# Four narrow products on the four column quarters of TensorE's array

The projections to C and B and the router's logits, until now four products added up in one accumulator, become four products into four quarters of the accumulator's partitions; the product that reads the copied result adds the quarters, and B gets one more product for that.

## The chip, the core and the metric

The kernel runs on one core of a Trainium2 chip. A core has TensorE (PE in the profile; its weight loads are PEld), VectorE (DVE), ScalarE (ACT), GpSimd (POOL) and SyncE (SP), which here only issues DMAs. Each engine works through its own instruction list in order; semaphores tie the lists together. The metric is the device time of one execution in microseconds.

## What is computed

A selective scan over 4096 tokens of 512 channels, with its residual, and behind it a mixture of eight experts, each token going to its best two. Cut to what matters here:

```python
x_dbl = jnp.einsum('bld,ed->ble', x, x_proj_w)       # 512 channels -> 128 + 16 + 16
delta_r = x_dbl[..., :DT_RANK]                        # 128, the rank of the time step
B = x_dbl[..., DT_RANK:DT_RANK + D_STATE]             # 16 states
C = x_dbl[..., DT_RANK + D_STATE:]                    # 16 states
delta = softplus(jnp.einsum('blr,dr->bld', delta_r, dt_proj_w) + dt_proj_b)
h = dA_t * h + dBu_t                                  # 16 states a channel, along time
y_t = jnp.einsum('bdn,bn->bd', h, C_t)
...
logits = jnp.einsum('gsd,de->gse', router_input, router_logits)   # 512 channels -> 8 experts
_, choices = jax.lax.approx_max_k(logits32, k=k)
gate_out = ragged_dot(sorted_xs, w_gate); act = gelu(gate) * up; ragged_dot(act, linear)
```

Everything is float32. Three of these sums run over 512 channels and have few outputs: C and B together 32 for each token, the logits 8.

## The kernel before

The tokens are cut into 8 chunks of 512. A chunk's scan is 64 steps: 16 states times 4 blocks of 128 channels. In each step POOL makes the drive (`drive`, L605), ACT the decay (`decay`, L801), DVE runs the scan (`scan`, L959), PE transposes one block of h (`transpose_h`, L1197) five steps later, and DVE adds its product with C to the output (`accumulate`, L975) one step after that. In the first chunks ACT and PE take part of these sums (`scale`, `add_up`).

Beside the steps stand three other kinds of work, each at fixed steps of a chunk, named by constants:

- the **prologue** of the next chunk: transposes of the normed rows, the projection to the rank (`project_rank`, steps 37 to 40), to C and B (`project_cb`, steps 42 to 45, one of the four products a step, L1164), then the time step (`time_rank`, L1186, from step 44; ACT's softplus behind it at L784 to L793), and C turned to tokens on partitions (`transpose_c`, L1179, step 47). ACT takes C and B out of PSUM at step 46 (`copy_cb`, L769); SP stores B in DRAM (`store_b`) and reads each row of it back on all partitions (`spread_b`) for POOL's drive.
- the **epilogue** of the chunk before: norm, transposes, logits (`logits`, steps 19 to 22, one product a step, L1226; for the second chunk two steps of two, for the last chunk all four at once), ACT's copy (L837), the turn to tokens (`transpose_logits`, L1234), and DVE's routing (`route`, `weights`, `places`, `table`), which ends in the rows being sent to DRAM in the experts' order.
- the **experts**, 71 tiles of 128 rows. A tile is 8 pieces of gate and up (`gate_up`, L1261), one transpose of rows (L1249) and four products down (`down`, L1274). In the scan's time 8 tiles a chunk are spread over the steps by a planner: `room(s)` says how many product passes step s has left beside its other work, and the pieces fill that. The rest of the tiles follows behind the scan. Their weights come by DMA when PE has ended an earlier tile.

PE's list is thus written step by step: transposes of h, epilogue, prologue, pieces. Eight PSUM banks hold the accumulators; four of them are a ring whose turns are planned ahead (`take_turn`).

A float32 product with 512 moving columns stands in PE's trace as two records, since the engine passes over it twice; a transpose stands as one. In PE's trace `128*32` after the tiles' names is the shape in which the array is used: rows times columns.

The start (`head`) is written out by hand: projections, `time_rank`, the first row of B spread by a product (`spread_first`, L1172), and on ACT, in this order, the copy of C and B, the first softplus, the copy of that row (L878), the next softplus and the first decays.

Of the kernel before, what the change touches and what calls it, by code (L numbers as in the profile page):

```python
# [12 lines left out]
P = 128  # L13
# [5 lines left out]
def selective_scan_moe_kernel(nc, x, A_log, D, x_proj_T, dt_proj_T, dt_bias, router_logits,  # L19
# [34 lines left out]

    ctx = ExitStack()
    with ctx:
# [3 lines left out]
        def sem(name):  # L60
# [16 lines left out]
        wr = sb("wr", [P, KB, E])  # L77
        escale = sb("escale", [P, E])
        iota_e = sb("iota_e", [P, E])
        region_of = sb("region_of", [P, E])  # L80
        pad_rows = sb("pad_rows", [P, ROW])
        pid = sb("pid", [P, 1])
# [8 lines left out]
        cb = sb("cb", [2 * NS, CH])  # L91
# [3 lines left out]
        lgT = zabs[0:E, 0]  # L95
# [73 lines left out]
            "pads_placed added tag_ready mean_ready mean2_ready down_half").split()}  # L169
# [18 lines left out]
        EPI = dict(ac_st=3, sp_x1=33, gp_r=14, ac_n=12, gp_rms=15, gp_tag=16, pe_x2=14, ac_x2=15, pe_lgT=19,  # L188
                   ac_lgT=23, pe_lg=24, dv_route=25, ac_ex=26, pe_rank=26, dv_place=28, dv_table=30, gp_rows=35, per=1)

        EPI_FIRST = dict(ac_st=3, sp_x1=33, gp_r=13, ac_n=10, gp_rms=14, gp_tag=15, pe_x2=11, ac_x2=12, pe_lgT=14,
# [5 lines left out]
        PE_RK, AC_RK, PE_CB, AC_CB, PE_CT, AC_CT, SP_B = 37, 41, 42, 46, 47, 48, 47  # L197
# [35 lines left out]
        def room(s):  # L233
# [5 lines left out]
            passes -= 1 * (s - at["pe_x2"] in range(TB)) + 2 * (s - at["pe_lgT"] in range(KB)) + 1.5 * (s == at["pe_rank"])  # L239
            passes -= 1 * (s in range(PE_U, PE_U + 2 * KB, 2)) + 2 * (s - PE_RK in range(KB)) + 2 * (s - PE_CB in range(KB))  # L240
# [100 lines left out]
        def take_turn(st, until, *what):  # L341
# [7 lines left out]
                                                                     ("b", 0), ("z", 0, 2), ("z", 0, 3), ("ct", 0)]  # L349
        for i, what in enumerate(head):  # L350
            take_turn(i - 2 * UNITS, i - 2 * UNITS, *what)
        for st in range(STEPS):
# [15 lines left out]
            if c is not None:  # L368
# [5 lines left out]
                for what, first, last in (("rk", PE_RK, AC_RK), ("cb", PE_CB, AC_CB), ("ct", PE_CT, AC_CT)):  # L374
                    if s == first:
                        take_turn(st, st - s + last, what, c)
# [65 lines left out]
        def _(sp):  # L442
# [116 lines left out]
        def _(gp):  # L559
# [84 lines left out]
            gp.memset(before[:], 1.0)  # L644
            gp.memset(pad_rows[:], 0.0)
# [22 lines left out]
            for st in range(STEPS):  # L668
# [3 lines left out]
                if c is not None:  # L672
# [6 lines left out]
                    if s in range(at["gp_rows"], at["gp_rows"] + TB * TOP_K):  # L679
                        send_rows(c, s - at["gp_rows"])  # L680
                    if c == LAST and s == at["gp_rows"] + TB * TOP_K:
                        gp.wait_ge(S["pad_ready"], 1)
                        for e in range(E):
# [19 lines left out]
        def _(ac):  # L703
# [130 lines left out]
            def copy_lgT(c):  # L834
                full(ac, "lgT", c)
                ac.wait_ge(S["delta_ready"], min(c + 2, NC) * KB)
                nc.scalar.copy(lgT, ring_bank("lgT", c)[0:E, :]).then_inc(free("lgT", c), 1)  # L837
# [40 lines left out]
            nc.scalar.copy(brep[:, 0], ring_bank("b", 0)[:]).then_inc(free("b", 0), 1)  # L878
            softplus_1(0, 1)
# [8 lines left out]
            for ahead in range(STEPS + AC_AHEAD):  # L888
# [28 lines left out]
                if c is not None:  # L917
# [11 lines left out]
                    if s == AC_CB:  # L929
                        copy_cb(c)  # L930
                    if s == AC_CT:
# [7 lines left out]
        def _(dv):  # L939
# [147 lines left out]
            for k in range(KB):  # L1087
                V.tensor_scalar(d_diag[:, k], ident[:], d_skip[:, k:k + 1], None, ALU.mult).then_inc(S["d_diag"], 1)
            for k in range(KB):
                V.tensor_scalar(wr[:, k], wr[:, k], rscale[:, k:k + 1], float(DM) ** -0.5, ALU.mult,  # L1090
# [31 lines left out]
        def _(pe):  # L1122
# [38 lines left out]
            def project_cb(c, k):  # L1161
                if k == 0:
                    begin("cb", c)
                last = nc.tensor.matmul(ring_bank("cb", c)[0:2 * NS, :], wcb[:, k, :], u[:, k, :], start=k == 0, stop=k == KB - 1)  # L1164
                if k == KB - 1:
# [208 lines left out]
```

## Time and profile before

| | |
|---|---|
| median of 3 runs | 1459.66 us (1457.64 to 1460.01) |
| the profiled execution | 1456.64 us, span from first to last instruction 1454.9 us |
| mean granted TensorE clock | 0.967 |
| PE busy | 1312.9 us, 90% of the span |
| DVE busy | 1037.4 us, 71% |
| POOL busy | 994.1 us, 68% |
| ACT busy | 948.4 us, 65% |
| mean DMA rate | 229 GB/s |

A busy share is an average over stretches with different limits: DVE has almost nothing to do after the scan, at about 1140 us. So the stretches are read one by one. A PE record lasts from its issue to the modelled end of its pass, and the next starts before that end; the chain of waits gives each PE group the time by which it moves the next one on, and that is the cost used here. Times in the views count from the span's start.

### The profile page before, as it was taken

How to read it: one execution, taken by the hardware profiler on the slowest of the kernel's cores; microseconds unless marked ns; L12 is line 12 of the kernel's file. 1: busy time of each engine (PE TensorE's matmuls, PEld its weight loads, DVE VectorE, ACT ScalarE, POOL GpSimd, SP SyncE). 2: the span in 40 equal slices, each digit the busy share in tenths (PEclk: the TensorE clock that was granted, in tenths of full speed). 3: DMA queues.
4: the chain of work that ended last, by engine and by line, in shares of the span. 5: the costliest groups of instructions: out<-in, count | busy, mean ns of one | idle time of the engine just before them, and what ended most of it. 6: DMA issues, size and time to landing. Idle time of an engine off the chain costs nothing.

```text
span 1454.9 us, 25693 instructions
## 1 busy us (share of the span) xinstructions
PE 1312.9 (90%) x8302; PEld 988.8 (68%) x8302; DVE 1037.4 (71%) x1425; ACT 948.4 (65%) x1615; POOL 994.1 (68%) x888
## 2 busy tenths in 40 slices
PE   4688799668999999999999999999988989999996
PEld 2345455336777688768776877687767768788884
DVE  2998898898999998999999989999995200000000
ACT  4778868855796779577966796778556334344342
POOL 4987979877987998799879987998681511111111
PEclk9799799888999999999999999999999999999998
DMA  3112130235786879688878887878877899999994
GB/s 113 44 36 74 37 114 28 87 139 191 234 279 224 307 250 282 222 297 262 277 238 291 264 259 255 282 233 273 289 250 264 274 367 327 337 344 328 337 331 119
DMA packets 153477, 333.04 MB, mean 229 GB/s; under 512 B 32448, under 2 KB 32960, under 8 KB 153344
## 3 DMA queue, kind: packets, MB, share of 16 engines
q1 hardware_dynamic: 137280, 293.31, 58.4%
q0 software_dynamic: 16064, 38.09, 11.3%
q8 instruction: 66, 1.08, 0.3%
q14 instruction: 67, 0.55, 0.1%
HBM read 284.36 MB, written 47.00 MB: 228 GB/s over the span
## 4 chain that ended last, share of the span: by engine, by line
PE 52%; DVE 12%; POOL 10%; issue 9%; ACT 9%; DMA 5%; SPq 2%; DVEq 0%; POOLq 0%; ACTq 0%
PE bank L1261 25%; PE bank L1274 11%; POOL dbu L605 8%; PE bank L1197 7%; DVE h L959 4%; DVE x L975 3%; DMA w_down<-expert_weights 3%; PE bank L1226 2%; PE bank L1164 2%; PE bank L1157 2%; ACT bank L801 2%; PE bank L1186 1%; PE bank L1249 1%; DMA brep<-b_rows 1%; ACT rows L825 1%
## 5 line engine op out<-in xcount | busy, mean ns | idle before, releaser
L605 POOL TENSOR_TENSOR dbu<-du,brep 128x512 f32<-128x512 f32 x512 | 671.8, 1496 | 66.7 <-DVE h L959 49.6
L959 DVE TENSOR_TENSOR_SCAN h<-bank,state,dbu 128x512 f32<-128x512 f32 x512 | 648.1, 1275 | 44.2 <-ACT bank L801 43.6
L1261 PEld LDWEIGHTS bank<-xT,w_gu 128*128 128x128 f32 x4544 | 537.5, 193 | 68.2 <-issue 58.3
L1261 PE MATMUL bank<-xT,w_gu 128*128 128x128 f32 x4544 | 557.1, 277 | 13.9 <-ACT u L832 9.0
L801 ACT ACTIVATE bank<-delta,a_neg 128x512 f32<-128x512 f32 x512 | 350.0, 687 | 255.0 <-DVE h L959 253.6
L1197 PEld LDWEIGHTS bank<-ident,h 128*128 128x128 f32 x2048 | 246.9, 146 | 212.2 <-issue 79.5
L1197 PE MATMUL bank<-ident,h 128*128 128x128 f32 x2048 | 325.0, 285 | 72.5 <-DVE x L975 47.8
L975 DVE SCALAR_TENSOR_TENSOR x<-bank,ct,x 128x512 f32<-128x512 f32 x440 | 321.3, 730 | 18.7 <-PE bank L1197 16.8
L634 POOL DMA_INDIRECT out<-ysb,aux x71 | 112.3, 1582 | 260.1 <-ACT ysb L862 207.0
L1071 DVE TENSOR_TENSOR act<-act,bank 128x512 f32<-128x512 f32 x71 | 48.5, 683 | 285.8 <-PE bank L1261 285.0
L1274 PE MATMUL bank<-w_down,act 128*128 128x512 f32 x432 | 208.0, 597 | 7.8 <-DMA w_down<-expert_weights 7.0
L1274 PEld LDWEIGHTS bank<-w_down,act 128*128 128x128 f32 x432 | 72.9, 191 | 58.5 <-issue 53.4
L862 ACT ACTIVATE ysb<-bank,aux 128x512 f32<-128x512 f32 x71 | 48.3, 680 | 90.4 <-PE bank L1274 79.7
L850 ACT ACT_TABLE_LOAD x71 | 91.1, 1283 | 1.3
L856 ACT ACT_TABLE_LOAD x71 | 91.1, 1283 | 1.2
L589 POOL DMA_INDIRECT sorted_rows<-rows,slot x64 | 64.3, 1004 | 38.4 <-DVE slot L1028 28.2
L1207 PE MATMUL bank<-xt,ident 128*128 128x512 f32 x144 | 81.5, 650 | 0.0
L847 ACT COPY xT<-bank 128x512 f32<-128x512 f32 x71 | 41.3, 581 | 58.5 <-PE bank L1249 58.5
L854 ACT ACTIVATE act<-bank 128x512 f32<-128x512 f32 x71 | 42.4, 597 | 45.9 <-PE bank L1261 45.4
L1274 PE MATMUL bank<-delta,act 128*128 128x512 f32 x136 | 62.2, 593 | 0.0
L815 ACT ACTIVATE xt<-bank,ct 128x512 f32<-128x512 f32 x72 | 48.4, 673 | 7.9 <-PE bank L1197 7.8
L1249 PE MATMUL bank<-ident,xt 128*128 128x128 f32 x284 | 43.4, 276 | 2.9 <-DMA xt<-sorted_rows 2.9
(148 smaller groups left out, 997.0 us busy)
## 6 DMA issues: line engine op xcount, KB each, us to landing
w_gu<-expert_weights SPq DMA_DIRECT2D x71, 2048.0 KB, 9.4
w_down<-expert_weights SPq DMA_DIRECT2D x108, 512.0 KB
brep<-b_rows SPq DMA_DIRECT2D x127, 256.0 KB, 6.3
xt<-sorted_rows SPq DMA_DIRECT2D x71, 256.0 KB, 6.7
delta<-expert_weights SPq DMA_DIRECT2D x34, 512.0 KB, 8.5
x_in<-x SPq DMA_DIRECT2D x8, 1024.0 KB, 6.4
out<-x SPq DMA_DIRECT2D x8, 1024.0 KB, 13.7
aux<-sorted_rows SPq DMA_DIRECT2D x142, 0.5 KB, 5.8
```

The costliest lines, as they stand in the source:

```text
L589: gp.indirect_dma_start(out=sorted_rows, out_offset=bass.IndirectOffsetOnAxis(ap=slot[:, k // TOP_K, k % TOP_K:k % TOP_K + 1], axis=0), in ...
L605: gp.tensor_tensor(dbu[:, st % BR], du[:, c % 2, k], brep[:, m % BRR], ALU.mult).then_inc(S["dbu_ready"], 1)
L634: gp.indirect_dma_start(out=out, out_offset=bass.IndirectOffsetOnAxis(ap=aux[:, g % AUXR, 0:1].bitcast(I32), axis=0), in_=ysb[:, g % 2], i ...
L801: nc.scalar.activation(da[st % DAR][:], delta[:, c % 2, k], ACT.Exp, scale=a_neg[:, k, n:n + 1])\
L850: nc.scalar.preload_act_table_set("gelu_apprx_tanh_and_others")
L856: nc.scalar.preload_act_table_set("natural_log_exp_and_others")
L959: V.tensor_tensor_scan(h[:, m % HG, k], da[st % DAR][:], dbu[:, st % BR], state[:, n, k:k + 1], ALU.mult, ALU.add).then_inc(S["scan_done"], 1)
L975: V.scalar_tensor_tensor(x1[:, c % 2, t], hT[q % HTR][:], ct[:, c % 2, t, n:n + 1], x1[:, c % 2, t], ALU.mult, ALU.add).then_inc(S["acc_do ...
L1197: last = nc.tensor.transpose(hT[q % HTR][:, k * P:(k + 1) * P], h[:, m % HG, k, t * P:(t + 1) * P], ident[:])
L1207: last = nc.tensor.matmul(ring_bank("y", c, t)[:], ident[:], xt[:, t], start=n == 0, stop=n == states(c) - 1)
L1261: last = nc.tensor.matmul(ring_bank(what, g)[:, j * P:(j + 1) * P], w_gu[:, g % 2, k, half * H + j * P:half * H + (j + 1) * P], xT[:, g % ...
L1274: last = nc.tensor.matmul(ring_bank("o", g)[:], act[:, g % 2, k, :], down_w[b][:, k, :], start=k == 0, stop=k == KB - 1)
```

## The change

The four products of `project_cb` no longer add up in one accumulator of 32 partitions. The k-th writes partitions 32k to 32k + 31 of the same bank, that is the k-th column quarter of the array. All four are issued in one step. ACT copies all 128 partitions. `adder` is a constant of 128 rows and 32 columns, with a one where the row's number modulo 32 is the column's: a product with it adds the four quarters. C, which was transposed from 16 rows, is now made by products of the copied block with `adder`, four with 128 rows and 16 moving columns; the logits likewise. B needs a product of its own with 512 moving columns (`add_b`), and a copy of its own (`copy_b`) into a place lent from `pad_rows`, from which it is stored. The logits' weights get zero columns up to 32 (`wr_q`).

```diff
-        EPI = dict(..., pe_lgT=19, ac_lgT=23, ...
+        EPI = dict(..., pe_lgT=22, ac_lgT=23, ...
-        EPI_FIRST = dict(..., pe_lgT=14, ac_lgT=16, ...
+        EPI_FIRST = dict(..., pe_lgT=15, ac_lgT=16, ...
-        PE_RK, AC_RK, PE_CB, AC_CB, PE_CT, AC_CT, SP_B = 37, 41, 42, 46, 47, 48, 47
+        PE_RK, AC_RK, PE_CB, AC_CB, PE_BS, AC_BS, PE_CT, AC_CT, SP_B = 37, 41, 42, 43, 44, 45, 47, 48, 47
...
-            passes -= 1 * (s - at["pe_x2"] in range(TB)) + 2 * (s - at["pe_lgT"] in range(KB)) + 1.5 * (s == at["pe_rank"])
-            passes -= 1 * (s in range(PE_U, PE_U + 2 * KB, 2)) + 2 * (s - PE_RK in range(KB)) + 2 * (s - PE_CB in range(KB))
+            passes -= 1 * (s - at["pe_x2"] in range(TB)) + 2 * (s == at["pe_lgT"]) + 1.5 * (s == at["pe_rank"])
+            passes -= 1 * (s in range(PE_U, PE_U + 2 * KB, 2)) + 2 * (s - PE_RK in range(KB)) + 2 * (s in (PE_CB, PE_BS))
...
             def store_b(c):
-                taken_away(sp, "cb", c)
-                sp.dma_start(b_rows[c * NS:(c + 1) * NS, :], cb[NS:2 * NS, :]).then_inc(S["b_stored"], 16)
+                taken_away(sp, "bs", c)
+                sp.dma_start(b_rows[c * NS:(c + 1) * NS, :], b_row).then_inc(S["b_stored"], 16)
...
             gp.memset(before[:], 1.0)
+            gp.memset(wr_q[:], 0.0).then_inc(S["filled"], 1)
             gp.memset(pad_rows[:], 0.0)
...
             def copy_cb(c):
                 full(ac, "cb", c)
+                if c >= 1:
+                    full(ac, "ct", c - 1)
+                nc.scalar.copy(cb[:], ring_bank("cb", c)[:]).then_inc(free("cb", c), 1)
+
+            def copy_b(c):
+                full(ac, "bs", c)
+                if c == 0:
+                    ac.wait_ge(S["rows_out"], 16)
+                    ac.wait_ge(S["x1_stored"], 16)
                 wait(ac, "b_stored", c * 16)
-                nc.scalar.copy(cb[:], ring_bank("cb", c)[0:2 * NS, :]).then_inc(free("cb", c), 1)
+                nc.scalar.copy(b_row, ring_bank("bs", c)[0:NS, :]).then_inc(free("bs", c), 1)
...
             nc.scalar.copy(brep[:, 0], ring_bank("b", 0)[:]).then_inc(free("b", 0), 1)
+            copy_b(0)
             softplus_1(0, 1)
...
+            V.tensor_reduce(adder[:], ident[:].rearrange("p (j m) -> p m j", m=Q), axis=AX_X, op=ALU.add).then_inc(S["adder_ready"], 1)
...
+            def project_cb(c):
+                to = begin("cb", c)
+                for k in range(KB):
+                    last = nc.tensor.matmul(to[k * Q:(k + 1) * Q, :], wcb[:, k, :], u[:, k, :], start=True, stop=True)
+                ended(last, "cb", c)
+
+            def add_b(c):
+                taken_away(pe, "cb", c)
+                to = begin("bs", c)
+                ended(nc.tensor.matmul(to[0:NS, :], adder[:, NS:2 * NS], cb[:], start=True, stop=True), "bs", c)
...
-                    last = nc.tensor.transpose(to[:, t * NS:(t + 1) * NS], cb[0:NS, t * P:(t + 1) * P], ident[0:NS, 0:NS])
+                    last = nc.tensor.matmul(to[:, t * NS:(t + 1) * NS], cb[:, t * P:(t + 1) * P], adder[:, 0:NS], start=True, stop=True)
...
+            def logits(c):
+                to = begin("lgT", c)
+                for t in range(TB):
+                    taken_away(pe, "x2", c, t)
+                for k in range(KB):
+                    last = nc.tensor.matmul(to[k * Q:(k + 1) * Q, :], wr_q[:, k, :], x2T[:, :, k, :], start=True, stop=True)
+                ended(last, "lgT", c)
...
-                    last = nc.tensor.transpose(to[:, t * E:(t + 1) * E], lgT[:, t * P:(t + 1) * P], ident[0:E, 0:E])
+                    last = nc.tensor.matmul(to[:, t * E:(t + 1) * E], lgT[:, t * P:(t + 1) * P], adder[:, 0:E], start=True, stop=True)
```

What this does to the order of two engines is shown at one place each: the prologue inside the sixth stretch of 64 steps, which lies at 640 us in the trace of before. First PE, before, from step 42 on; `h` are the transposes, `u,wcb` the products for C and B, `dr,wdt` the time step:

```order
L1164 MATMUL bank<-u,wcb 32x512 [waits ring_free1]
L1197 MATMUL bank<-ident,h 128x128 [waits acc_done]
L1197 MATMUL bank<-ident,h 128x128 x3
L1164 MATMUL bank<-u,wcb 32x512
L1261 MATMUL bank<-xT,w_gu 128x128 x4
L1197 MATMUL bank<-ident,h 128x128 [waits acc_done]
L1197 MATMUL bank<-ident,h 128x128 x3
L1164 MATMUL bank<-u,wcb 32x512
L1186 MATMUL bank<-dr,wdt 128x512 [waits ring_free2,ring_free3]
L1197 MATMUL bank<-ident,h 128x128 [waits acc_done,scan_done]
L1197 MATMUL bank<-ident,h 128x128 x3
L1164 MATMUL bank<-u,wcb 32x512
```

The same place of the changed program (other line numbers, the same names; `cb,adder` is `add_b`):

```order
L1194 MATMUL bank<-u,wcb 32x512 [waits ring_free1]
L1194 MATMUL bank<-u,wcb 32x512 x3
L1294 MATMUL bank<-xT,w_gu 128x128 x4
L1231 MATMUL bank<-ident,h 128x128 [waits acc_done]
L1231 MATMUL bank<-ident,h 128x128 x3
L1294 MATMUL bank<-xT,w_gu 128x128 x4
L1282 MATMUL bank<-ident,xt 128x128 [waits ring_free2,xt_in1]
L1282 MATMUL bank<-ident,xt 128x128 x3
L1231 MATMUL bank<-ident,h 128x128 [waits acc_done]
L1231 MATMUL bank<-ident,h 128x128 x3
L1200 MATMUL bank<-cb,adder 16x512 [waits ring_free3,ring_free1]
L1220 MATMUL bank<-dr,wdt 128x512 [waits ring_free1,ring_free3]
```

The four products stand together, the pieces of the experts fill steps 43 and 45, and the product for B stands ahead of the first time step. Now ACT at the same place, before; `bank<-delta,a_neg` is a decay, `zabs<-bank,bdt` the first function of the softplus:

```order
L801 ACTIVATE bank<-delta,a_neg 128x512 [waits scan_done] x2
L819 COPY state<-h 128x4 [waits scan_done]
L801 ACTIVATE bank<-delta,a_neg 128x512 [waits scan_done] x2
L784 ACTIVATE zabs<-bank,bdt 128x512 [waits da_ready,ring_full0,delta_ready,ring_full2]
L786 ACTIVATE delta<-bank,bdt 128x512
L789 ACTIVATE zabs<-zabs 128x512 [waits z_ready]
L801 ACTIVATE bank<-delta,a_neg 128x512 [waits scan_done]
L847 COPY xT<-bank 128x512 [waits ring_full0,ring_full3]
L769 COPY cb<-bank 32x512 [waits b_stored,ring_full1]
```

And changed (`pad_rows<-bank` is `copy_b`):

```order
L825 ACTIVATE bank<-delta,a_neg 128x512 [waits scan_done] x2
L843 COPY state<-h 128x4 [waits scan_done]
L785 COPY cb<-bank 128x512 [waits ring_full2,ring_full1]
L825 ACTIVATE bank<-delta,a_neg 128x512 [waits scan_done]
L871 COPY xT<-bank 128x512 [waits ring_full2]
L825 ACTIVATE bank<-delta,a_neg 128x512 [waits scan_done]
L793 COPY pad_rows<-bank 16x512 [waits b_stored,ring_full3]
L808 ACTIVATE zabs<-bank,bdt 128x512 [waits da_ready,ring_full2,delta_ready,ring_full1]
```

The copy of C and B moved from behind the first softplus to a place ahead of two decays, and the copy of B stands ahead of the softplus.

## Rows read from the trace of the kernel before

**Rows 1.** Busy time by stretch: engine, us busy (x instructions), clock, DMA share, GB/s.
```profile
core 0: us, PE busy (x) PEld busy (x) DVE busy (x) ACT busy (x) POOL busy (x), PEclk, DMA share, GB/s
...
623.00:766.00 143.00, 138.60 (x944) 108.86 (x943) 134.06 (x186) 108.46 (x191) 125.39 (x109) 1.00 0.82 266
...
1200.00:1300.00 100.00, 100.00 (x694) 82.78 (x693) 6.17 (x9) 40.75 (x47) 14.42 (x10) 1.00 1.01 336
```

**Rows 2.** DVE's waits from 337 to 1053 us: total us, times, longest.
```profile
DVE h L959 <- ACT bank L801: 21.4, 35, 1.4
DVE act L1071 <- PE bank L1261: 8.9, 10, 1.0
DVE x L975 <- PE bank L1197: 8.4, 24, 2.1
```

**Rows 3.** Chain of waits, 623 to 766 us: start, us on the chain, what.
```profile
628.35 0.89 PE bank L1261 x8
...
629.68 0.86 PE bank L1157 x2
...
639.76 0.97 PE bank L1164 x2
...
642.30 1.09 PE bank L1261 x8
...
650.46 0.35 PE bank L1179 x4
650.80 1.05 PE bank L1186 x2
...
665.50 0.45 PE bank L1249 x4
...
671.98 9.56 DMA w_down<-expert_weights
681.68 1.10 PE bank L1274 x2
```

**Rows 4.** Timeline of weight loads, 639 to 642 us: start, us, instruction, idle before.
```profile
639.69 0.14 PEld L1164 LDWEIGHTS bank<-u,wcb 128*32 128x32 f32 x2 [0.17 <-issue]
```

**Rows 5.** Chain of waits, 1030 to 1215 us: last logits, rank products.
```profile
1129.47 3.53 PE bank L1226 x8
...
1137.53 0.22 PE bank L1242 x2
```

**Rows 6.** Timeline of DVE, 623 to 766 us.
```profile
643.43 0.69 DVE L1071 TENSOR_TENSOR act<-act,bank 128x512 f32<-128x512 f32 x1 [0.88 <-PE bank L1261]
...
695.16 0.69 DVE L1071 TENSOR_TENSOR act<-act,bank 128x512 f32<-128x512 f32 x1 [1.03 <-PE bank L1261]
```

**Rows 7.** Timeline of ACT, 625 to 668 us.
```profile
641.94 0.69 ACT L801 ACTIVATE bank<-delta,a_neg 128x512 f32<-128x512 f32 x1 [1.02 <-DVE h L959]
645.35 0.70 ACT L801 ACTIVATE bank<-delta,a_neg 128x512 f32<-128x512 f32 x1 [2.71 <-DVE h L959]
```

**Rows 8.** Chain of waits, 95 to 116 us: the second chunk's prologue.
```profile
101.70 0.98 PE bank L1164 x2
...
107.53 1.06 PE bank L1186 x2
```

**Rows 9.** Timeline of all engines, 0 to 14 us.
```profile
11.32 0.20 POOL L644 MEMSET before<- 128x128 f32 x1
```

**Rows 10.** Timeline of all engines, 13 to 40 us: the start.
```profile
13.49 2.07 PE L1284 MATMUL bank<-w_gu,ones 128*128 128x128 f32 x8 [13.49 <-POOL pad_rows L661]
...
22.18 1.90 PE L1164 MATMUL bank<-u,wcb 128*32 128x512 f32 x4
...
27.01 0.57 ACT L769 COPY cb<-bank 32x512 f32<-32x512 f32 x1
...
29.11 0.58 ACT L878 COPY brep<-bank 128x512 f32<-128x512 f32 x1 [1.00 <-PE bank L1172]
...
29.59 0.69 ACT L784 ACTIVATE zabs<-bank,bdt 128x512 f32<-128x512 f32 x1
```

More of the change, by code:

```diff
@@ L53, in selective_scan_moe_kernel @@
     XTR, AUXR = 2, 8
+    Q = 32
+    assert P == KB * Q and 2 * NS == Q and E <= Q
     ctx = ExitStack()
@@ L373, in selective_scan_moe_kernel @@
                     take_turn(st, st + AC_BASE - PE_BASE, "base", c, s - PE_BASE)
-                for what, first, last in (("rk", PE_RK, AC_RK), ("cb", PE_CB, AC_CB), ("ct", PE_CT, AC_CT)):
+                for what, first, last in (("rk", PE_RK, AC_RK), ("cb", PE_CB, AC_CB), ("bs", PE_BS, AC_BS),
+                                          ("ct", PE_CT, AC_CT)):
                     if s == first:
@@ L680, in _ @@
                         send_rows(c, s - at["gp_rows"])
+                    if c == LAST and s == at["gp_r"]:
+                        gp.wait_ge(S["b_stored"], 16 * NC)
+                        gp.memset(b_row, 0.0).then_inc(S["pad_again"], 1)
                     if c == LAST and s == at["gp_rows"] + TB * TOP_K:
                         gp.wait_ge(S["pad_ready"], 1)
+                        gp.wait_ge(S["pad_again"], 1)
                         for e in range(E):
@@ L930, in _ @@
                         copy_cb(c)
+                    if s == AC_BS:
+                        copy_b(c)
                     if s == AC_CT:
@@ L1159, in project_rank @@
                     ended(last, "rk", c)
[L1161 to L1165, printed above, removed]
-                    ended(last, "cb", c)
+            def project_cb(c):
[7 more added lines that the diff above has]
+                ended(nc.tensor.matmul(to[0:NS, :], adder[:, NS:2 * NS], cb[:], start=True, stop=True), "bs", c)
             def spread_first():
@@ L1218, in transpose_x2 @@
                 ended(last, "x2", c, t)
-            def logits(c, k):
-                if k == 0:
-                    begin("lgT", c)
-                    for t in range(TB):
-                        taken_away(pe, "x2", c, t)
-                last = nc.tensor.matmul(ring_bank("lgT", c)[0:E, :], wr[:, k, :], x2T[:, :, k, :], start=k == 0, stop=k == KB - 1)
-                if k == KB - 1:
-                    ended(last, "lgT", c)
+            def logits(c):
[5 more added lines that the diff above has]
+                ended(last, "lgT", c)
             def transpose_logits(c):
@@ L1289, in _ @@
                 project_rank(0, k)
-            for k in range(KB):
-                project_cb(0, k)
-                if k == KB // 2 - 1:
-                    time_rank(0, 0)
+            pe.wait_ge(S["adder_ready"], 1)
+            project_cb(0)
+            time_rank(0, 0)
             time_rank(0, 1)
             spread_first()
+            add_b(0)
             time_rank(0, 2)
@@ L1309, in _ @@
                         transpose_x2(c, t)
-                    for k in parts(s, at["pe_lgT"], at["per"]):
-                        logits(c, k)
+                    if s == at["pe_lgT"]:
+                        logits(c)
                     if s == at["pe_lg"]:
@@ L1321, in _ @@
                         project_rank(c, s - PE_RK)
-                    if s in range(PE_CB, PE_CB + KB):
-                        project_cb(c, s - PE_CB)
+                    if s == PE_CB:
+                        project_cb(c)
+                    if s == PE_BS:
+                        add_b(c)
                     if s == PE_CT:
```

22 lines of the change are left out of this document (13 added, 9 removed).

## Prediction

> **What bounds the kernel now.** I read the busy shares by stretch first, then who waits for whom, then the chain of waits in one stretch, and the timelines where the change acts. The shares [rows 1] show two kinds of stretch. Behind the scan PE alone is full. In the scan, from 337 to 1053 us, five chunks run at 143 us each, and there PE is busy 138.6 of 143 us and DVE 134.1: two engines near their limit, tied to each other step by step. So work taken from PE there can be worth only what DVE now waits for PE. That is a short list [rows 2]: 8.9 us at the gates and 8.4 us at the sums, 17.3 us over five chunks or 3.5 us a chunk; 21.4 us more are waits for ACT, which a faster PE does not mend by itself. The products of the change are on the chain in that stretch [rows 3]: PE carries it from 623 to 666 us, the products for C and B among it, then a load of weights that PE's progress sets off (9.56 us), then PE again.
>
> **What the change does to PE's work.** A float32 product with 512 columns moves PE on by 0.86 us, two passes of 0.43 (L1157 in [rows 3]). A product in the 32-column shape costs more: it takes 0.97 itself, and the next product takes 1.09 instead of 0.89 [rows 3], in L1164 and the two rows of L1261. That is 0.11 + 0.20, so about 0.3 us for each visit to the narrow shape. Four such visits for C and B, four for the logits: 8 x (0.86 + 0.3) = 9.3 us a chunk. The turns to tokens have 4 short transposes in 0.35 and make the next product 0.19 longer (L1179 and L1186 in [rows 3]): 0.55 each, 1.1 for both. Together 10.4 us a chunk before.
>
> After: one visit with four products for C and B, 0.3 + X, the same for the logits, 0.3 + X, one visit for B, 0.86 + 0.3 = 1.16. The turns become 4 float32 products, 8 passes with a full weight load each; the nearest row is the rank products, two passes in 0.22 (L1242 in [rows 5]), so 8 x 0.11 = 0.9 each and no change of shape. Sum: 3.6 + 2X.
>
> X, the time of four products on four column quarters, is the unknown: no row of before shows two products at once. One after another X = 8 x 0.43 = 3.4 us; all four at once 0.86. PE's list has the two passes of one product next to each other, and both use the same quarter. If the list is started in order, the second pass of quarter k waits for the first, and the first pass of quarter k + 1 can start with it: five pass times in place of eight, X = 5 x 0.43 = 2.1. I take 2.1: it needs only that quarters run side by side and that order is kept. PE then has 7.8 us of this work instead of 10.4, 2.6 less a chunk. The bounds are 5.3 us (0.86) and 3.6 + 6.8 = 10.4 us (3.4), that is 5.1 less and nothing less.
>
> The weight loads are a place to weigh. The two loads of a narrow product both lie within 0.14 us [rows 4], so the second one is done while the first pass streams, and I count no load. The Trainium skill, "TensorE: Matmul & The Clock Gate", section "Part 3: Packing small matmuls — row/col tiling", says that a weight load runs beside a running product only if it is for other rows of the array; by that rule seven loads of 0.11 us (an estimate with this trace's duration) would lie open in each group, X would be 2.9, and most of the gain gone. The row contradicts the rule for the same rows.
>
> **What of it arrives.** In the five full chunks:
>
> - C and B with their turn: 4 x 1.16 + 0.55 = 5.2 before, 0.3 + 2.1 + 1.16 + 0.9 = 4.5 after, so 0.7 us less, on the chain up to 666 us, and behind it the load of weights and the gate for which DVE waits 1.03 us [rows 6]. It arrives whole: 0.7. The gate at 643 us, for which DVE waits 0.88 [rows 6], gains nothing: its last piece stood behind two of the four products, now behind all four and one piece moved up.
> - The logits with their turn: 5.2 before, 0.3 + 2.1 + 0.9 = 3.3 after, 1.9 less. PE comes to them after a stretch in which ACT is late, and gains where DVE's next waits for PE are; half, 0.9.
>
> So 1.6 us a chunk, 8.0 for five; bounds 0.7 (the logits' part lost) and 2.6 (all of it).
>
> The other chunks: the second chunk's prologue has three of the four products ahead of the first time step and on the chain [rows 8]; 3 x 1.16 = 3.5 become 0.3 + 2.1 + 1.16 = 3.6, a loss of 0.1. The third's is not on the chain: 0. The logits of the first chunk: 1.9 less, half, 0.9. Of the second, two visits of two: 2 x (1.72 + 0.3) + 0.55 = 4.6 to 3.3, 1.3 less, half, 0.65. The last chunk's logits are one visit on the chain, 3.53 us [rows 5]; 1.3 less for X, 0.3 more for the turn: 1.0.
>
> The start loses. ACT's list is the limit there, and the parts that it waits for get longer. The first time step stood behind half of the products, 1.90 us (L1164 in [rows 10]), now behind 0.3 + 2.1: +0.5. ACT now copies B between the copy of the spread row and the next softplus, which follow each other now (L878 and L784 in [rows 10]). It waits for `add_b`, 1.16 us behind the product that it copies, less its own copy 0.58: 0.6, and then copies for 0.57 (L769 in [rows 10]); with waits that pass over, 1.0 in all. One more memset of 0.2 us [rows 9] stands ahead of the constants for which PE's first product waits (L1284 in [rows 10]); +0.1. Start: 1.6 us. The pad stores for which that copy also waits are sent behind the constants, at 13.5 us (L1284 in [rows 10]), and it comes at 30. B's store goes later by some 4 us, but its row is needed only by POOL's fifth product.
>
> Costs put at nothing: the copy of B, 0.57 us a chunk on ACT, and ACT's new wait for the four products one step behind them. Both fall where ACT waits for DVE, 1.02 and 2.71 us at 642 to 645 us [rows 7]. If that cover were gone, each 0.5 us would reach the scan, 2.5 us over five chunks. Behind `add_b` on PE, which waits for ACT's copy, stands the first time step; two steps lie between, so I expect no wait. SP's list keeps its order; POOL's gets one memset more at the end, whose wait, for the last store of B, is long over by then.
>
> Sum: 8.0 - 0.1 + 0.9 + 0.65 + 1.0 - 1.6 = 8.9 us less. The profiled execution took 1456.64 us, 1.7 beside its span of 1454.9; that gives 1447.8. It lies 3.0 below the median of the runs shown, so against the median: 1450.8 us.
>
> **Rivals.** *All four at once* (X = 0.86). The Trainium skill, in the section named, gives four column tiles as one product's time and some 4 ns for each further tile. Worked out here from rows: C and B 5.2 to 3.2, the logits 5.2 to 2.1, together 5.1 a chunk, of which DVE's 3.5 us of waits for PE are the ceiling; 3.0 arrive, 15 in five chunks. Second prologue 3.5 - 2.3 = 1.2, early logits 1.6 + 1.3, last logits 2.3, start -0.4 (its first term turns to -0.7): 21 us, 1438.7. For it: only that the quarters share no output partition. Against it: the two passes of one quarter stand next to each other in the list, and the second can't start before the first has streamed. The same section of the Trainium skill has products start and end in the order of the program; by that, 2.1.
>
> *One after another* (X = 3.4), the case on the other side, slower. PE's work stays the same, 10.4, but what stood in four steps stands in one. C and B with their turn take 0.3 + 3.4 + 1.16 + 0.9 = 5.8 instead of 5.2, and the gate behind them comes 1.3 us later, which DVE already waits for; the logits win 0.6, half of it arrives. Some 1.0 us lost a chunk, 5 in five. The second prologue loses 4.9 - 3.5 = 1.4, the turn of the last logits 0.3, the start 1.6 + 1.3 = 2.9; early logits win 0.3. Together 9.3: 1469. It decides from X = 2.7 up, where a straight line between this sum and the forecast's crosses zero. For it: no row shows two products at once, and a change of shape holds up the product behind it [rows 3].
>
> *PE is freed and nothing comes of it* (X at or under 2.1, but DVE and ACT keep the pace). For it: 21.4 of DVE's 38.7 us of waits are for ACT [rows 2], and DVE is busy 94%. Then only the start's 1.6 and the last logits' 1.0 remain: 1460.3. Against it: 17.3 us of waits for PE.
>
> **How the numbers follow.** Two at a time, as forecast: 0.42, 1450.8, its own range 1446 to 1456 from the bounds 0.7 and 2.6 a chunk and half of the start. All at once: 0.25, 1438.7. One after another: 0.20, 1469. No effect: 0.13, 1460. A measurement of this kernel tells 0.2%, 2.9 us, from no change. Faster by more: 0.8 of the first, nearly all of the second and a little of the last, 0.34 + 0.24 + 0.03 = 0.61; slower: 0.17 of the third, 0.04 of the first, 0.03 of the last, 0.24; within: 0.15. The range 1436 to 1468 leaves out the far end of the second and half of the third.
>
> **What would show it.** The group of four on the chain: about 2.1 us of PE for C and B and the same for the logits, against 0.9 or 3.4. The turns about 0.9 us. In rows like [rows 2], DVE's waits for PE down from 17.3 to about 10, those for ACT unchanged. DVE's first scan about 1.6 us later. Wrong it would be by ACT's copy behind the four products holding back a decay for which DVE waits, or by `add_b` waiting for that copy.

## The result and the profile after

The changed kernel took 1454.68 us, median of 20 runs (1448.73 to 1460.34), against 1457.96 us for the kernel before in the same session. The ratio is 0.9974, with a 95% interval of 0.9964 to 0.9985: faster by 0.26%, some 3.8 us, and clear of the noise. The forecast was 1450.8, 8.9 us less than the kernel before. The profiled execution took 1455.77 us with a span of 1454.0, so its own difference to the profiled execution of before is only 0.9 us.

First the times by stretch, which answer to [rows 1] (us busy of each engine, instructions in brackets, granted clock, DMA share, GB/s):

```profile
623.00:766.00 143.00, 135.75 (x945) 109.03 (x944) 132.18 (x184) 108.75 (x188) 124.32 (x108) 0.99 0.81 262
1200.00:1300.00 100.00, 99.03 (x681) 81.17 (x681) 6.19 (x9) 39.93 (x45) 13.90 (x9) 1.00 1.00 333
```

PE has 2.9 us less to do in a full chunk, and DVE's busy time did not rise: the time that PE gave back became idle time. DVE's waits from 337 to 1053 us, against [rows 2] (total us, times, longest), say for whom:

```profile
DVE h L986 <- ACT bank L825: 34.4, 41, 2.2
DVE x L1002 <- PE bank L1231: 5.9, 13, 2.4
DVE act L1098 <- PE bank L1294: 1.9, 4, 0.5
```

The waits for PE fell from 17.3 to 7.8 us, more than forecast. The waits for ACT rose from 21.4 to 34.4 us, which nothing in the forecast had. So two things are to be explained: a PE gain larger than forecast, and 13 us of new waits for ACT.

The PE gain first. The products of one chunk in PE's timeline (start, us, instruction, passes), where [rows 3] had four visits of 0.97 us each:

```profile
635.77 1.07 PE L1194 MATMUL bank<-u,wcb 128*32 128x512 f32 x8
636.76 1.16 PE L1294 MATMUL bank<-xT,w_gu 128*128 128x128 f32 x8
...
640.06 1.03 PE L1200 MATMUL bank<-cb,adder 128*16 128x512 f32 x2
641.02 1.13 PE L1220 MATMUL bank<-dr,wdt 128*128 128x512 f32 x2
```

All eight passes of the four products move PE on by 0.99 us (635.77 to 636.76). That is one product's time, not the 0.3 + 2.1 of the forecast. Pass by pass, in the first chunk four records start at 22.888, 22.895, 22.902 and 22.908 us, and four more from 23.342 to 23.362. A record doesn't name its quarter; I read them as the four first passes, then the four second ones. The weight loads of that group, which answer to [rows 4], are the other half of it:

```profile
22.89 0.16 PEld L1194 LDWEIGHTS bank<-u,wcb 128*32 128x32 f32 x8 [0.76 <-issue]
```

Eight loads in 0.16 us, and all but the first while passes of the same rows stream. The Trainium skill, "TensorE: Matmul & The Clock Gate", Part 3, has a load beside a running product only for other rows of the array; this trace has it for the same rows, in seven of these eight.

The last logits and their turn on the chain of waits (start, us on the chain), against the 3.53 us of [rows 5]:

```profile
1126.42 0.99 PE bank L1260 x8
1127.42 1.09 PE bank L1294 x8
1128.51 0.81 PE bank L1267 x8
```

Here too the group is 0.99 us, the product behind it 0.20 longer than the 0.89 of [rows 3], and the turn 0.81.

Now the new waits. ACT's timeline in a full chunk, and under it DVE's:

```profile
654.15 1.28 ACT L874 ACT_TABLE_LOAD   x1
655.44 0.60 ACT L878 ACTIVATE act<-bank 128x512 f32<-128x512 f32 x1
656.06 1.28 ACT L880 ACT_TABLE_LOAD   x1
657.35 0.69 ACT L808 ACTIVATE zabs<-bank,bdt 128x512 f32<-128x512 f32 x1
657.94 0.68 ACT L810 ACTIVATE delta<-bank,bdt 128x512 f32<-128x512 f32 x1
658.51 0.63 ACT L813 ACTIVATE zabs<-zabs 128x512 f32<-128x512 f32 x1
659.03 0.69 ACT L825 ACTIVATE bank<-delta,a_neg 128x512 f32<-128x512 f32 x1
```

```profile
659.75 1.28 DVE L986 TENSOR_TENSOR_SCAN h<-bank,state,dbu 128x512 f32<-128x512 f32 x1 [1.92 <-ACT bank L825]
```

A gelu with its two table loads is a block of 3.2 us. Here the first part of a softplus (L808 to L813, 1.7 us) stands straight behind it, and only then the decay for which DVE waits: 1.92 us. In the kernel before, the planner had this gelu at step 52, one step later, behind that part of the softplus and a decay:

```profile
658.87 0.62 ACT L789 ACTIVATE zabs<-zabs 128x512 f32<-128x512 f32 x1
659.39 0.69 ACT L801 ACTIVATE bank<-delta,a_neg 128x512 f32<-128x512 f32 x1
660.09 1.28 ACT L850 ACT_TABLE_LOAD   x1
```

In the changed kernel it is at step 51. It is not the only one that moved: the gelus stood at steps 3, 10, 19, 28, 31, 39, 52 and 60 of a full chunk and now stand at 3, 11, 20, 27, 31, 40, 51 and 59. Over the four chunks of the table below, DVE's waits for ACT rose from 4.9 to 9.6 us in steps 48 to 64, and as much in steps 0 to 16, from 2.1 to 7.1. The diff's two lines in `room` had moved them: they count where PE has passes free, and the gelus hang on the pieces that the count places.

### The profile page after: what moved, and what is told of

Same layout as the page of the kernel before. It is cut to its first block and busy times, and to the rows that moved or that the text cites. A ratio compares the mean times of both kernels' runs of the same rounds, so it can differ in the third digit from the quotient of the medians.

```text
span 1454.0 us, 25882 instructions
## 1 busy us (share of the span) xinstructions
PE 1293.3 (89%) x8382; PEld 991.9 (68%) x8382; DVE 1034.0 (71%) x1426; ACT 954.4 (66%) x1623; POOL 995.0 (68%) x890
## 5 line engine op out<-in xcount | busy, mean ns | idle before, releaser
L1231 PE MATMUL bank<-ident,h 128*128 128x128 f32 x2048 | 328.3, 286 | 89.7 <-DVE x L1002 64.4
L1307 PE MATMUL bank<-w_down,act 128*128 128x512 f32 x432 | 211.3, 602 | 0.2 <-ACT act L878 0.2
L1282 PE MATMUL bank<-ident,xt 128*128 128x128 f32 x284 | 43.5, 276 | 5.5 <-DMA xt<-sorted_rows 3.1
```

The costliest lines, as they stand in the source:

```text
L1231: last = nc.tensor.transpose(hT[q % HTR][:, k * P:(k + 1) * P], h[:, m % HG, k, t * P:(t + 1) * P], ident[:])
L1307: last = nc.tensor.matmul(ring_bank("o", g)[:], act[:, g % 2, k, :], down_w[b][:, k, :], start=k == 0, stop=k == KB - 1)
```

## The experiments

Four chunks stand whole between 396 and 969 us. This table has the mean length of their quarters of 16 steps each, from the starts of DVE's scans in each profiled execution (us):

| kernel | time | ratio, 95% interval | steps 0-16 | 16-32 | 32-48 | 48-64 | chunk |
|---|---|---|---|---|---|---|---|
| before | 1457.96 | | 33.9 | 43.6 | 33.2 | 32.4 | 143.1 |
| changed | 1454.68 | 0.9974 (0.9964-0.9985) | 34.2 | 43.3 | 31.5 | 34.2 | 143.2 |
| 1 changed, old plan | 1440.41 | 0.9863 (0.9847-0.9879) | 33.7 | 43.3 | 31.9 | 32.1 | 141.0 |
| 2 before, new plan | 1491.14 | 1.0206 (1.0189-1.0222) | 34.2 | 48.0 | 33.7 | 34.1 | 149.9 |
| 3 copy of B later | 1457.42 | 0.9986 (0.9975-0.9998) | 34.2 | 43.3 | 31.6 | 34.2 | 143.2 |
| 4 before, grouped | 1459.71 | 1.0001 (0.9991-1.0010) | 33.4 | 44.1 | 34.4 | 32.0 | 144.0 |
| 5 gelu 51 to 52 | 1451.13 | 0.9954 (0.9938-0.9971) | 34.2 | 43.7 | 31.5 | 32.9 | 142.3 |
| 6 C and B alone, old plan | 1448.99 | 0.9943 (0.9925-0.9961) | 33.6 | 43.8 | 32.1 | 32.8 | 142.3 |
| 7 logits alone, old plan | 1451.79 | 0.9960 (0.9947-0.9974) | 34.2 | 43.1 | 33.2 | 32.4 | 142.9 |
| 8 old plan, two steps moved | 1438.58 | 0.9865 (0.9847-0.9883) | 33.9 | 43.2 | 31.9 | 31.6 | 140.5 |
| 9 old count for C and B | 1446.37 | 0.9918 (0.9899-0.9936) | 34.4 | 42.8 | 31.5 | 32.5 | 141.2 |
| 10 old count for logits | 1438.84 | 0.9866 (0.9844-0.9888) | 32.5 | 43.5 | 33.6 | 32.5 | 142.1 |
| 11 as 10, gelu 31 to 33 | 1437.88 | 0.9856 (0.9841-0.9871) | 32.5 | 44.0 | 31.9 | 32.5 | 140.9 |
| 12 as 11, gelu 50 to 53 | 1445.08 | 0.9905 (0.9889-0.9921) | 32.5 | 43.5 | 34.1 | 32.6 | 142.7 |

The kernel before took 1459.79 us beside runs 1 to 4, 1457.25 beside 5 to 8, 1457.09 beside 9 and 10, 1459.34 beside 11 and 12. Kernels of different sessions are compared by their ratios. The quarters are those of one execution: that of run 5 took 1444.48 us, 6.7 less than its median. And the time also changes where the table doesn't look: from the start of the last scan to the end it is 349.9 us before, 352.3 changed, 348.8 in run 1 and 346.5 in run 10.

My theory was that the shifted pieces give back what PE saved. The rivals: ACT's list is longer by a copy, and DVE and ACT set the pace whatever PE does.

**1. The change with the old plan.**

```diff
-  ... + 2 * (s == at["pe_lgT"]) + ...
+  ... + 2 * (s - 19 in range(KB)) + ...
-  ... + 2 * (s in (PE_CB, PE_BS))
+  ... + 2 * (s - PE_CB in range(KB))
```

> The changed kernel with one thing undone: the two lines of the planner's `room` that count PE's free passes are those of before, so the experts' pieces, and with them ACT's blocks of gelu, stand at the steps that they had before (gelu at 3, 10, 19, 28, 31, 39, 52, 60 instead of 3, 11, 20, 27, 31, 40, 51, 59). The products stay as changed. Theory 1, the shifted pieces: in the changed kernel steps 48 to 64 of each full chunk lost 1.8 us, because the gelu of step 51 stands straight ahead of a softplus and the decay behind it, and steps 32 to 48 gained 1.7; with the pieces back the loss goes and the gain stays, 5 x 1.8 = 9 us less than the changed kernel's 1454.7: about 1446, and DVE's waits for ACT from 337 to 1053 us fall from 34.4 towards 21. Theory 2, ACT's longer list (one more copy of 0.57 us a chunk, another three steps earlier): the steps of the gelus do not matter; as the changed kernel, 1454 to 1456. Theory 3, DVE and ACT set the pace whatever PE does: also 1454 to 1456, with other waits in the place of those that go.

1440.41 us, ratio 0.9863: by the ratios 20 us under the kernel before, and 16 under the changed one. Its waits of DVE, 337 to 1053 us:

```profile
DVE h L986 <- ACT bank L825: 23.6, 37, 1.4
DVE act L1098 <- PE bank L1294: 4.3, 5, 1.0
DVE x L1002 <- PE bank L1231: 3.2, 8, 1.0
```

The waits for ACT are back near the 21.4 of [rows 2], and those for PE stay low. Both rivals fall: ACT's list has the same extra copy here, and a freed PE is worth 20 us to the same DVE and ACT. The gain is larger than I expected, 1440.41 against 1446. Between the two profiled executions, 2.5 us of the 14.9 come by the start of the fourth chunk, 9.0 in the four chunks of the table, none in the last, and 3.5 behind the last scan.

**2. The old products with the new plan.** In the kernel before:

```diff
-  ... + 2 * (s - at["pe_lgT"] in range(KB)) + ...
+  ... + 2 * (s == 22) + ...
-  ... + 2 * (s - PE_CB in range(KB))
+  ... + 2 * (s in (42, 44))
```

> The kernel before, with only the changed kernel's count of PE's free passes in `room`: the experts' pieces and the gelus stand at the steps of the changed kernel, all products are as before. Theory 1, the shifted pieces: slower than before by what the shift costs, 1 to 1.8 us in each of five chunks, 1463 to 1467. Theories 2 and 3 (ACT's longer list; DVE and ACT set the pace): the pieces' steps are worth nothing, within 2 us of before, 1456 to 1460.

1491.14 us, ratio 1.0206: 30 us slower, some four times what I expected.

```profile
DVE h L959 <- ACT bank L801: 34.1, 40, 2.2
DVE x L975 <- PE bank L1197: 20.9, 28, 2.4
DVE act L1071 <- PE bank L1261: 14.5, 10, 2.2
```

The waits for ACT are those of the changed kernel (34.1 and 34.4 us), so they come with the plan, not with the products. The waits for PE double to 35.4, most of it in steps 16 to 32 (48.0 us instead of 43.6): the new count puts five pieces on steps 19 to 21 instead of two, where the old products still stand. So the 30 us hold that crowding too.

**3. The copy of B two steps later**, in the changed kernel:

```diff
-  ... PE_BS, AC_BS, ... = ... 44, 45, ...
+  ... PE_BS, AC_BS, ... = ... 44, 47, ...
```

> The changed kernel with ACT's new copy of B two steps later, at step 47 instead of 45, so that it does not stand beside the first softplus of the chunk. Theory 2, ACT's longer list: the copy delays the decays of steps 45 and 46, so moving it gives 0.3 to 0.6 us a chunk back, 1451 to 1453. Theories 1 and 3: as the changed kernel, 1454 to 1456.

1457.42 us, ratio 0.9986: no gain, and every quarter as in the changed kernel within 0.1 us. The copy costs nothing where it stands, as the prediction had it.

**4. Four old products in one step, on one quarter.** The kernel before, its accumulating products moved together.

```diff
-  if s in range(PE_CB, PE_CB + KB): project_cb(c, s - PE_CB)
+  if s == PE_CB:
+      for k in range(KB): project_cb(c, k)
```

The logits likewise, and `AC_CB` 43.

> The kernel before with its own four accumulating products for C and B, and for the logits, but all four of a group in one step (C and B at step 42 with ACT's copy at 43, the logits at step 22), its plan, its single copy and its short transposes kept: one visit to the narrow shape instead of four, nothing side by side. By the prediction's terms PE saves 3 visits of 0.3 us in each group, 1.8 us a chunk, against 5.1 with the quarters side by side. If the number of visits is what counts, the span falls by 3 to 9 us, 1449 to 1455; if only the time side by side counts, within 2 us of before. If four long products in one step hold back the gate behind them, it is slower, 1460 to 1464.

1459.71 us, ratio 1.0001. In its PE timeline the same four products, on one quarter:

```profile
641.14 3.62 PE L1166 MATMUL bank<-u,wcb 128*32 128x512 f32 x8
644.69 0.66 PE L1199 MATMUL bank<-ident,h 128*128 128x128 f32 x4
```

They move PE on by 3.55 us, side by side by 0.99: a factor of 3.6. So grouping by itself is worth nothing here, and the gain of run 1 is that of the quarters running at once. What fewer visits save, the long block costs again: steps 32 to 48 take 34.4 us instead of 33.2, and DVE's waits for the sums rise from 8.4 to 19.2 us while those at the gates fall from 8.9 to 4.2.

**5. One gelu moved by one step in the changed kernel.**

```diff
+  gelu_step = [st + (st % UNITS == 51 and st < SCAN_STEPS) for st in gelu_step]
```

> The changed kernel with its own plan, but the gelu that stands at step 51 of each chunk one step later, at 52, so that it no longer stands ahead of the softplus of step 51. The experts' pieces on PE stay where the changed kernel has them. The old plan was worth 14 us (1454.7 to 1440.4). If what it cures is ACT's block, the gelu in front of the softplus, this one step gives most of the loss of steps 48 to 64 back, 1.8 us in each of five chunks, 9 us: about 1446. If what it cures is the order of PE's pieces, nothing: 1453 to 1456.

1451.13 us, ratio 0.9954. In its profiled execution steps 48 to 64 fall from 34.2 to 32.9 us and the waits for ACT from 34.4 to 25.6. So the block in front of the softplus is a cause, but by the ratios, whose intervals just overlap, it carries some 3 us of the 16. I had taken it for most of it.

**6 and 7. Each part of the change alone, both with the old plan.** In 6 the logits and their turn are those of before; in 7 it is C, B and the start. Against run 1:

```diff
-  if s == at["pe_lgT"]: logits(c)                                    # 6
+  for k in parts(s, at["pe_lgT"], at["per"]): logits(c, k)
-  if s == PE_CB: project_cb(c)                                       # 7
-  if s == PE_BS: add_b(c)
+  if s in range(PE_CB, PE_CB + KB): project_cb(c, s - PE_CB)
```

> Only the C and B part of the change (with B's own product and the start), the logits and their turn as before, the pieces at the steps of before. The whole change with the old pieces gave 1440.4 against 1459.8, 19 us. By the prediction's terms for C and B (0.7 us a chunk, the start 1.6 lost, the second prologue 0.1 lost) 2 us less, 1458. With four products as one in 0.9 us (2.0 us a chunk, second prologue 1.2, start 0.4 lost): 10 to 11 us less, 1449.

> Only the logits' part of the change, C, B and the start as before, the pieces at the steps of before. By the prediction's terms (0.9 us a chunk, 1.55 for the early chunks, 1.0 for the last logits) 7 us less, 1453. With four products as one in 0.9 us and half of it arriving (1.5 us a chunk, early 2.9, last 2.3): 12 to 13 us less, 1447. If ACT is what DVE waits for beside the logits, so that PE's gain there is worth nothing: 2 us less, from the last logits alone, 1458. If the two parts add up, this one's gain and that of the C and B part make 19 us together.

C and B alone are worth 8.3 us (0.9943), near what I expected of four products as one; the logits alone 5.8 (0.9960), half of the 12 to 13 that I expected so. Together that is 14; both at once gave 20 (run 1), so they help each other. The rows show little of the reason. DVE's waits at gates and sums are 17.3 us before, 10.6 in 6, 15.7 in 7 and 7.5 with both: they fall by 8.3 in the two together and by 9.8 at once. The waits for ACT are 25.5, 23.7 and 23.6. Where the rest comes from stays open.

**8. Two steps moved in run 1**: the gelu of step 52 to 53, the gate of step 5 to 6.

```diff
+  gelu_step = [st + (st % UNITS == 52 and st < SCAN_STEPS) for st in gelu_step]
+  gate_step = [st + (st % UNITS == 5 and st < SCAN_STEPS) for st in gate_step]
```

> The changed kernel with the pieces at the steps of before, and two steps moved by one: the gelu of step 52 to 53, where ACT has no softplus, and the gate of step 5 to 6, for whose product DVE waits 1.03 us. Against 1440.4 with the old plan alone. If ACT's block of gelu and softplus is what DVE waits for at step 55 (1.43 us), and the gate at 5 is only early: up to 2.4 us a chunk, 8 to 12 us less, 1429 to 1433. If DVE's waits then only move to the next decay, or the gate one step later holds back what stands behind it: 1439 to 1442.

1438.58 us, ratio 0.9865 against 0.9863: the same. Steps 48 to 64 gained 0.5 us and steps 0 to 16 lost 0.2; the wait at the gate of step 5 went, and DVE waited for a decay one step on.

**9 and 10. One of the two counts undone at a time in the changed kernel.** 
```diff
-  ... + 2 * (s in (PE_CB, PE_BS))                                    # 9
+  ... + 2 * (s - PE_CB in range(KB))
-  ... + 2 * (s == at["pe_lgT"]) + ...                                # 10
+  ... + 2 * (s - 19 in range(KB)) + ...
```

> The changed kernel with only the planner's count for C and B as before (four steps of 2 passes at 42 to 45, where the changed one counts 42 and 44); the count for the logits stays as changed. The gelus then stand at 4, 11, 20, 27, 31, 40, 52, 60: the late one off the softplus of step 51, the early one still at 11, just ahead of the sums and norms of step 12. If the late gelu is what costs most, near the kernel with the whole old plan: 1441 to 1446. If the early part of the plan (the pieces and the gelu around steps 11 to 24, which the logits' count moves) costs most: 1448 to 1455.

> The changed kernel with only the planner's count for the logits as before (four steps of 2 passes from 19, where the changed one counts step 22 alone); the count for C and B stays as changed. The gelus stand at 2, 10, 19, 28, 31, 40, 50, 59: the late one at a step without a softplus, the early one at 10 as before. Any theory by which the cost lies in gelus that meet ACT's other work: at or below the kernel with the whole old plan, 1436 to 1442. If the cost is PE's pieces standing on the steps of the four products for C and B: 1446 to 1455.

The old count for C and B alone gives half of the 16 us back (0.9918), that for the logits alone all of it (0.9866). Each moves the gelu off step 51, to 52 and to 50. Kernel 9 keeps the other one at step 11, just ahead of the sums and norms that start at step 12, and keeps the slow steps 0 to 16 with it (34.4 us); 10 has it at step 10 as before, and 32.5. But run 1 has it at step 10 too, and 33.7. And the 6 us between the two profiled executions don't lie in the scan at all: the last scan starts at 1092.93 us in 9 and at 1092.89 in 10, and from there to the end it is 352.4 and 346.5 us. The order of the two recounts is thus shown, its cause is not. Kernel 10 has a loss of its own in steps 32 to 48, 33.6 us. Its stretches around 756 us (columns as above; the clock is the third number from the end):

```profile
750.00:756.00 6.00, 4.07 (x33) 3.33 (x31) 5.53 (x8) 5.75 (x9) 5.16 (x4) 1.00 1.05 393
756.00:758.00 2.00, 1.93 (x3) 0.90 (x4) 2.00 (x3) 2.00 (x5) 1.93 (x2) 0.51 1.06 298
```

and PE there:

```profile
756.07 3.65 PE L1307 MATMUL bank<-w_down,act 128*128 128x512 f32 x4 [1.86 <-ACT u L767]
```

PE had waited 1.86 us for ACT's copy of `u`, which stood behind a gelu, and the granted clock then was 0.51, the level of 1.2 GHz: four records, two products, took 3.65 us. In run 1 the same products in the same place, after a wait of 1.71 us, had a granted clock of 1.00 and took 1.99:

```profile
755.49 1.99 PE L1307 MATMUL bank<-w_down,act 128*128 128x512 f32 x4 [1.71 <-ACT u L767]
```

**11 and 12. Gelus moved off busy steps in kernel 10**, and with each its gate, two steps behind it: 33 to 35 in both, and 53 to 55 in 12.

```diff
+  gelu_step = [st + 2 * (st % UNITS == 31 and st < SCAN_STEPS) for st in gelu_step]      # 11
+  gelu_step = [st + {31: 2, 50: 3}.get(st % UNITS, 0) * (st < SCAN_STEPS) for st in gelu_step]   # 12
```

> The changed kernel with the logits counted as before, and the gelu of step 31 moved to 33. In the kernel with the logits' old count PE waited 1.86 us at step 34 for a bank that ACT's copy of `u` frees behind that gelu, and then worked some 3.5 us at a granted clock of 0.5; steps 32 to 48 took 34.0 us in three of five chunks instead of 31.5. If the gelu of step 31 is what holds that copy back: 2 us in three chunks, 6 us less than 1438.8, 1432 to 1435. If the copy of step 34 is then held back in its place: no change, 1437 to 1441.

> As the run with the gelu at 33, and the gelu of step 50 at 53 too, both at steps at which ACT has no softplus. In the kernel with the dodged gelus steps 48 to 64 took 31.6 us with the gelu at 53, with the logits' old count and the gelu at 50 they took 32.5. If each gelu's place is worth what its quarter showed: 0.9 us a chunk, 4 us less than the run beside it. If not, as that run within 2 us.

Run 11 has the lowest ratio, 0.9856, but its interval overlaps those of 1, 8 and 10: those four are one result, 1.3 to 1.4% under the kernel before, and any of them beats both kernels. In its last three full chunks steps 32 to 48 went from 34.0 to 31.4 us, as expected; steps 16 to 32 took part of it. The 6 us that I expected of this didn't come. Between the profiled executions the last scan starts 4.4 us earlier than in 10, and 2.8 of them are lost behind it (349.3 us from there to the end, against 346.5), where PE now waits for the weights of the products down, which it doesn't in 10:

```profile
1145.55 1.96 PE L1308 MATMUL bank<-delta,act 128*128 128x512 f32 x4 [1.37 <-DMA delta<-expert_weights]
1149.24 1.98 PE L1308 MATMUL bank<-delta,act 128*128 128x512 f32 x4 [1.73 <-DMA delta<-expert_weights]
```

DVE's waits in the scan are the shortest of all for ACT, and those for PE have grown in their place:

```profile
DVE h L987 <- ACT bank L826: 15.4, 22, 1.4
DVE x L1003 <- PE bank L1232: 12.6, 25, 2.4
DVE act L1099 <- PE bank L1295: 2.1, 4, 0.5
```

Run 12 lost what it should have won. In three of its chunks PE waited 3.1 us at step 34 for the gelu of step 33, then had a granted clock of 0.52 for 3 us, and DVE waited 3.5 us for its sums.

## Why the prediction came out as it did

**X, the time of four products, was mis-sized**: 2.1 us in the sum, 0.89 measured (0.99 for the group and 0.20 on the next product, less the 0.3 for the change of shape). The step that failed is the sentence that PE's list has the two passes of a product next to each other, and that the second holds up the next quarter. The list holds products; the trace, as I read its records, has all first passes, then all second ones. The row that I had, two loads in 0.14 us [rows 4], could not tell this. The rival *all four at once* was right on it, and the Trainium skill's rule of one product's time for four column tiles ("TensorE: Matmul & The Clock Gate", Part 3) agrees: 0.89 against 0.86 for one. Run 4 shows the same products one after another at 3.55.

**What of it arrives**: with the old plan 2.1 us a chunk (143.1 to 141.0), against 1.6 forecast and 3.0 in that rival. The chunks ahead of them gained 4.2 us by the scans' starts, against the forecast of 1.45 and the rival's 4.1. That rival's time, 1438.7, is near what the change does when nothing else moves, 1440.41. That it is so near is in part luck: it had 15 us in the five full chunks, where the profiled executions of before and run 1 show 8.6 in four and 1.4 in the last, and they lie 15.7 us apart where the ratio says 20.

**The other products** were sized right: B with its change of shape 0.96 + 0.10, against 1.16; the turn 0.81 on the chain, 0.9 forecast. So was ACT's copy of B, at nothing in the loop (run 3).

**The start** was forecast 1.6 us later; the first scan came 0.35 later, at 33.76 instead of 33.41 us. That is within the scatter: runs with the start of before have it at 32.56 and 32.87, runs with the changed start at 32.44 to 33.70. Against [rows 10], ACT at the start:

```profile
28.52 0.58 ACT L902 COPY brep<-bank 128x512 f32<-128x512 f32 x1 [0.69 <-PE bank L1206]
29.48 0.57 ACT L793 COPY pad_rows<-bank 16x512 f32<-16x512 f32 x1 [0.38 <-PE bank L1200]
29.96 0.67 ACT L808 ACTIVATE zabs<-bank,bdt 128x512 f32<-128x512 f32 x1
```

The copy of B has the price that I gave it: the second softplus follows the spread row's copy by 1.44 us instead of 0.48. But that row was copied 0.6 us earlier, 5.6 us behind the first product for C and B instead of 6.9, since X is short. The term failed by the same X.

**The step that was missing** is the plan. The diff's lines in `room` were in front of me, and no term had them: the costs put at nothing were the copy and a wait, and "those for ACT unchanged" was among the signs to look for. They rose by 13 us. The cause that the prediction named for such a case, ACT's copy behind the four products, it is not: run 1 has that copy at the same step, and 23.6 us. Runs 1 and 2 show the plan's price, about 16 us with the new products and 30 with the old ones. That the forecast came near is luck: two misses of opposite sign nearly cancelled, some 12 us too little for X and 16 us not counted for the plan. With the forecast's own X, the plan's price would have made the kernel slower.

**The rival that nothing comes of it** looked near by the time, 1460 against 1454.68, and its reason was wrong: DVE and ACT don't hold the pace, run 1 is 20 us faster with them unchanged.

What stays open: which of the moved pieces carries the rest of the plan's price. The gelu of step 51 alone is some 3 us of it (run 5) and steps 0 to 16 some 0.5 us a chunk. Another part lies behind the last scan, where in the profiled executions PE stood idle for 13.0 us in the changed kernel and 9.2 in run 1, in pauses of over 0.3 us. The two longest of the changed kernel that stand ahead of gate products:

```profile
1154.26 7.38 PE L1294 MATMUL bank<-xT,w_gu 128*128 128x128 f32 x64 [2.88 <-issue]
1169.71 9.01 PE L1294 MATMUL bank<-xT,w_gu 128*128 128x128 f32 x64 [4.19 <-issue]
```

The kernel before has one such pause there, 4.96 us. The views name no releaser for these pauses ("issue"), but the landing of the gates' weights tells it. For the second pause, the issue of that load and its time to landing:

```profile
1153.15 0.58 SPq L505 DMA_DIRECT2D w_gu<-expert_weights  x1
DMA to landing us min/median/max: 16.5/16.5/16.5
```

It lands at 1169.62 us, 0.09 us ahead of the product. For the first pause the landing is at 1154.17, in the kernel before at 1172.40 ahead of 1172.50, in run 1 at 1156.34 ahead of 1156.43: the same 0.09 us each time. So PE waits there for weights, and what the plan costs behind the scan is in part the time at which they come. Why they come later there under the new plan no run tells apart.

## What to carry to other kernels

When a diff touches the numbers of a planner, price the plan as a change of its own: list which steps the blocks of each engine stand on before and after, and look what each long block now stands in front of. Try a faster operation with the old plan first: here that separates 20 us of gain from 16 us of loss, which together look like a change that does little. Look behind the stretch that you made faster, too: run 11 gained 4.4 us up to the last scan and lost 2.8 of them to weights that had not landed. And narrow products that reduce into the same output can go on the column quarters as separate partial sums, where a product that follows anyway can add them up.

## What the runs showed of the chip

Four float32 products of 32 columns on four quarters take 0.99 us in place of 3.55, with the change of shape in both, and their eight weight loads lie within 0.16 us. Two switches of ACT's tables around a gelu took 1.28 us each with nothing behind them: the gelu started at 655.44 after a load from 654.15, and the next function right after the second. The Trainium skill, "ScalarE: Activation LUTs", section "What ACT_TABLE_LOAD costs", adds a drain of 1.38 us to each such switch; this trace has the same 1.28 us for the load and no drain, 3.2 us for the block and not 5.9 (an estimate from that page's figures). Two waits of PE of nearly the same length in the same place, 1.86 and 1.71 us, were followed by granted clocks of 0.51 and 1.00. In three chunks of run 10 that wait was 1.86 us, the two products behind it took 3.59, 3.65 and 2.79 us, and steps 32 to 48 took 34.0; in the fourth it was 0.93 us, the products took 1.98, and the steps 32.4.
